# Merging a setup block of small filter weights into the first stage of an eight-core, four-layer kernel, with its loads on two queues

## The chip, the cores and the metric

The kernel runs on all 8 NeuronCores of one Trainium2 chip, with two of the 16 images on each core and no exchange between cores. The metric is device time in microseconds (us) of the slowest core. Each core has a matrix engine (TensorE, PE in the profile), VectorE (DVE), ScalarE (ACT), GpSimd (POOL), and the queue engine SyncE (SP). DMAs can be issued by SP and by ACT.

## What is computed

Four residual layers on an image of 96 x 32 x 32. Only the first two matter here.

```python
x = x + L0(gn(x))   # per channel a small net 1-3-3-3-1, softplus of the matrices, tanh of the factors
x = x + L1(gn(x))   # long convolution by FFT; its 55x55 filter comes from a network:
h = sin(f1 * (W1 @ z + b1)); h = sin(f2 * (W2 @ h + b2)); k = W3 @ h
k = k * (exp(-distance * |deltas|) + shift)
x = x + L2(gn(x))   # a state-space scan over 1024 pixels
x = x + L3(gn(x))   # 5x5 filters that depend on the pixel
```

`gn` is a group norm over groups of 3 channels.

## The kernel before

The program has three blocks one behind the other, with a barrier between them: `setup`, `stage_a` (layers 0 and 1) and `stage_c` (layers 2 and 3).

**`setup`** loads the parameters of layer 0 (`pm`, `pf`, `pb`, `mask`), then `x[0]` and eight tensors for the filter network (`MLP_LOADS`), all on SP's queue. DVE and ACT compute the softplus of `pm` (absolute value, Exp, Ln, two corrections), ACT also the tanh of `pf`. DVE spreads the results into block-diagonal weights `w2u`, `w3`, `w4` and `w2`. PE makes three tiny products in turn, whose sums with the biases are the offsets `c2`, `c3`, `c4`.

**`stage_a`** works in turns. Turn -1 prepares image 0 and makes the filter of layer 1, turn 0 runs the 12 units of image 0's layer 0, turn 1 those of image 1, and so on. In turn -1:

- PE `layer_product(0)`: `W1 @ z` into two banks (400 and 384 columns).
- ACT `network`: for each layer, the scale and bias of both parts (Identity, line 847), then Sin of both parts (line 851). Between the two layers it takes Exp of `decay` (128 x 2640) and of `alog`.
- DVE `angles(layer)`: six linked instructions for each of the two parts (lines 561 to 568), which bring the angles into the range of Sin. `signs()` first makes `sir` and `nabs`.
- POOL: `decay = dist * nabs` in one instruction over 128 x 2640 (line 774); after the Exp, `decay += shift` in one instruction of the same size (line 780); after that `wconv`, `bdt2`, `sel`, `nega` for layer 2.
- The group norm of image 0: statistics on DVE, `group_sums` on PE (line 922), `group_spread`, `guard` (641), `rsqrt` on POOL (769), `normalise` on DVE (646). SP then copies the normalised image with 15 DMAs into the tiles from which layer 0 reads (`spread`, lines 747 and 749).
- PE `taps_product` (972), 8 banks, and DVE `taps` (578), which multiplies each bank by `decay` into `kt`. PE then waits for the last of them and begins turn 0 with its first `second(0)` (line 902).

Each engine runs its instructions in the order in which the code is written. The order of the DVE's pieces of turn -1 is set by the loop over `k`: norm statistics at k = 0, `group_spread` and `angles(0)` at k = 1, `guard` at k = 2, `normalise`, `angles(1)` and `taps` at k = 3.

Of the kernel before, what the change touches and what calls it, by code (L numbers as in the profile page):

```python
# [24 lines left out]
F32 = mybir.dt.float32  # L25
# [11 lines left out]
G3 = 3  # L37
# [7 lines left out]
KK = 55  # L45
# [70 lines left out]
MLP_LOADS = ("gavg", "z4", "w1t", "w2t", "w3t", "sir", "dsh", "dist")  # L116
PREPARED_LOADS = ("alog", "cw", "win", "sel_f", "perd")
SPECTRUM_LOADS = ("eye", "fkv", "fku")
REST_LOADS = ("fxj", "fxi", "finv", "fout", "eye128", "inside", "ysel", "biasc", "wz", "wbc", "dd", "wout", "filt")
# [101 lines left out]
def setup(nc, env, I):  # L221

    with ExitStack() as ctx:
        tiles = Arena(env["late"], env["a_from"])

        def sb(name, shape):
            return tiles.take(shape)

        def sem(name):
            return ctx.enter_context(nc.semaphore(name))  # L230

        pm = sb("pm", [128, 36])
        pf = sb("pf", [C, 9])
        tf = env["tanh_f"]
        pb = sb("pb", [C, 10])
        mask = sb("mask", [128, 32])
        sp_t = sb("sp_t", [128, 4, 36])
        msp = sb("msp", [128, 36])
        lin = sb("lin", [128, 3, 9])
        w2u = sb("w2u", [C, G3, C])  # L240
        bank = [ctx.enter_context(nc.psum_tensor(f"setup_bank{i}", [128, 512], F32)) for i in range(3)]

        loaded = sem("setup_loaded")
        dve = sem("setup_dve")
        act = sem("setup_act")
        pe = sem("setup_pe")
        loads = [(pm, "pm"), (pf, "pf"), (pb, "pb"), (mask, "mask")]
        block = ctx.enter_context(nc.Block())
        n_loads = 16 * len(loads)
        marks = {}  # L250

        @block.vector
        def _(v):
            ch = Chain(v, dve)
            v.wait_ge(loaded, n_loads)

            ch.link(nc.vector.scalar_tensor_tensor(out=sp_t[:, 0, :], in0=pm[:], scalar=-1.0, in1=pm[:], op0=ALU.mult, op1=ALU.max))
            marks["abs"] = ch.n
            v.wait_ge(act, 1)
            ch.link(nc.vector.tensor_scalar(sp_t[:, 2, :], sp_t[:, 1, :], 1.0, -1.0, ALU.add, ALU.add))  # L260
            ch.link(nc.vector.tensor_tensor(sp_t[:, 2, :], sp_t[:, 1, :], sp_t[:, 2, :], ALU.subtract))
            v.wait_ge(act, 2)
            ch.link(nc.vector.tensor_tensor(sp_t[:, 2, :], sp_t[:, 2, :], sp_t[:, 3, :], ALU.add))
            ch.link(nc.vector.scalar_tensor_tensor(out=msp[:], in0=pm[:], scalar=0.0, in1=sp_t[:, 2, :],
                                                   op0=ALU.max, op1=ALU.add))

            nc.vector.tensor_copy(env["m0"][:], msp[0:C, 0:3])
            for side, half in ((0, -0.5), (1, 0.5)):
                last = nc.vector.scalar_tensor_tensor(out=env["c1"][:, :, side], in0=msp[0:C, 0:3], scalar=half,
                                                      in1=pb[:, 0:3], op0=ALU.mult, op1=ALU.add)  # L270
            ch.link(last)

            def blocks(dst, rows, values, n):

                return nc.vector.tensor_tensor(dst, mask[rows].unsqueeze(1).broadcast_to([rows.stop - rows.start, n, 32]),
                                               values.unsqueeze(2).broadcast_to([rows.stop - rows.start, n, 32]), ALU.mult)

            main, r = slice(0, C), slice(C, 128)
            blocks(w2u[:].rearrange("p s (o c) -> p (s o) c", c=32), main, msp[main, 3:12], 9)
            blocks(env["w3"][:].rearrange("p s (o c) -> p (s o) c", c=32), main, msp[main, 12:21], 9)  # L280
            ch.link(blocks(env["w4"][:], main, msp[main, 21:24], 3))
            marks["w_ready"] = ch.n


            m1x = msp[r, 0:27].rearrange("p (s q o) -> p s q o", s=3, q=3)
            m0x = msp[r, 27:36].rearrange("p (s o) -> p s o", s=3)
            for s in range(G3):
                last = nc.vector.tensor_tensor(lin[r, :, 3 * s:3 * s + 3].rearrange("p o q -> p q o"), m1x[:, s],
                                               m0x[:, s].unsqueeze(1).broadcast_to([32, 3, 3]), ALU.mult)
            ch.link(last)  # L290
            ch.link(nc.vector.tensor_tensor(lin[r, 0, :], lin[r, 0, :], lin[r, 1, :], ALU.add))
            ch.link(nc.vector.tensor_tensor(lin[r, 0, :], lin[r, 0, :], lin[r, 2, :], ALU.add))
            blocks(env["w2"][r].rearrange("p s (o c) -> p (s o) c", c=32), r, lin[r, 0, :], 9)
            v.wait_ge(act, 3)
            ch.link(nc.vector.tensor_tensor(env["w2"][0:C], w2u[:], tf[:, 0:3].unsqueeze(2).broadcast_to([C, G3, C]), ALU.mult))

            for n, (dst, col) in enumerate((("c2", 3), ("c3", 6))):
                v.wait_ge(pe, n + 1)
                ch.link(nc.vector.tensor_tensor(env[dst][:], bank[n][0:C, 0:6].rearrange("p (s q) -> p s q", q=2),
                                                pb[:, col:col + 3].unsqueeze(2).broadcast_to([C, G3, 2]), ALU.add))  # L300
                marks[dst] = ch.n
            v.wait_ge(pe, 3)
            ch.link(nc.vector.tensor_scalar(env["c4"][:], bank[2][0:C, 0:2], pb[:, 9:10], None, ALU.add))

        @block.scalar
        def _(a):
            a.wait_ge(dve, marks["abs"])
            nc.scalar.activation(sp_t[:, 1, :], sp_t[:, 0, :], ACT.Exp, scale=-1.0).then_inc(act, 1)
            a.wait_ge(act, 1)
            nc.scalar.activation(sp_t[:, 3, :], sp_t[:, 1, :], ACT.Ln, bias=1.0).then_inc(act, 1)  # L310
            a.wait_ge(loaded, n_loads)
            nc.scalar.activation(tf[:], pf[:], ACT.Tanh).then_inc(act, 1)

        @block.tensor
        def _(t):
            t.wait_ge(dve, marks["w_ready"])
            for s in range(G3):
                mm = nc.tensor.matmul(bank[0][0:C, 2 * s:2 * s + 2], w2u[:, s, :], env["c1"][:, s, :], start=True, stop=True)
            mm.then_inc(pe, 1)
            t.wait_ge(dve, marks["c2"])  # L320
            for s in range(G3):
                mm = nc.tensor.matmul(bank[1][0:C, 2 * s:2 * s + 2], env["w3"][:, s, :], env["c2"][:, s, :], start=True, stop=True)
            mm.then_inc(pe, 1)
            t.wait_ge(dve, marks["c3"])
            for s in range(G3):
# [52 lines left out]
def stage_a(nc, env, I):  # L378

    with ExitStack() as ctx:  # L380
# [157 lines left out]
        def _(v):  # L538
            def turn(b, par, front=False, units=False, tail=False):
# [41 lines left out]
                if b < 0:  # L581
                    signs()
# [1779 lines left out]
```

## Time and profile before

| | |
|---|---|
| device time, 3 runs | 494.32 us median (494.06 to 495.14) |
| profiled execution | 495.07 us, span 493.3 us on core 6 |
| spans of the 8 cores | 489.6 to 493.3 us |
| busy on core 6 | DVE 77%, PE 75%, ACT 44%, POOL 42% of the span |
| start of `stage_a`'s first product on PE | 13.51 us |
| start of turn 0's first product on PE | 48.78 us |
| start of `stage_c` (POOL's first instruction in it) | 160.6 us |

The profile names each instruction by its line and engine. "granted clock" (PEclk) is the share of 2.4 GHz that TensorE had: 1.00 is 2.4 GHz, 0.50 is 1.2 GHz.

### The profile page before, as it was taken

The page shows a single profiled execution, that of the slowest core. Times are in us where ns is not written, and L with a number is a line of the kernel's source. Part 1 is how long each engine was busy: PE and PEld are TensorE (multiplying, and loading weights), DVE is VectorE, ACT ScalarE, POOL GpSimd, SP SyncE. Part 2 cuts the span into 40 slices and gives each one's busy share as a digit, 9 for nine tenths or more (in the row PEclk, how much of TensorE's full clock was granted, in tenths as well). Part 3 has the DMA queues.
Part 4 walks back from the last instruction along what each step waited for, and adds up shares of the span by engine and source line. Part 5 has one row for each costly group of instructions (what it writes and reads, how often), then busy time and mean ns, then how long its engine had stood idle before and what let it go on. Part 6 is the DMA issues. An engine that isn't in the chain of part 4 may idle for free.

```text
span 493.3 us, 4431 instructions; the slowest of 8 cores (489.6 to 493.3 us)
## 1 busy us (share of the span) xinstructions
PE 370.8 (75%) x1354; PEld 160.9 (33%) x1354; DVE 378.6 (77%) x460; ACT 214.6 (44%) x281; POOL 204.7 (42%) x320
## 2 busy tenths in 40 slices
PE   1417999978795987686498853779547998688886
PEld 1107543223231522232133211223124553235543
DVE  3766677778887403959997989879998999844994
ACT  3253688956510526247925883265932222011000
POOL 0461000100100000069589897184766999990000
PEclk9855799979978598595879976557767799799999
DMA  3770051400000001796279582592585962000600
GB/s 84 159 166 6 0 123 38 116 2 0 0 0 0 3 0 27 169 225 155 65 180 237 143 191 53 124 252 73 123 209 141 244 156 52 1 0 23 200 0 32
DMA packets 17344, 46.53 MB, mean 94 GB/s; under 512 B 5115, under 2 KB 6841, under 8 KB 17197
## 3 DMA queue, kind: packets, MB, share of 16 engines
q1 hardware_dynamic: 17321, 46.26, 39.1%
q8 instruction: 11, 0.18, 0.2%
q14 instruction: 12, 0.10, 0.1%
HBM read 30.45 MB, written 2.62 MB: 67 GB/s over the span
## 4 chain that ended last, share of the span: by engine, by line
PE 27%; DVE 24%; issue 6%; ACT 4%; DMA 2%; POOL 2%; SPq 1%; DVEq 0%; ACTq 0%; POOLq 0%
DVE delta_rows L2024 9%; PE spare L1677 6%; PE ysum L1581 4%; PE spare L1531 3%; PE spare L1592 3%; DVE late L1304 3%; PE ysum L1677 3%; DVE late L1368 3%; PE delta_rows L1696 2%; DMA late<-du_scratch 2%; DVE late L2024 1%; ACT delta_rows L1840 1%; DVE early L2049 1%; PE delta_rows L153 1%; DVE early L2055 1%
## 5 line engine op out<-in xcount | busy, mean ns | idle before, releaser
L1346 POOL TENSOR_TENSOR late<-late,early 128x256 f32<-128x256 f32 x192 | 124.5, 682 | 67.5 <-DMA late<-du_scratch 67.5
L1840 ACT ACTIVATE delta_rows<-delta_rows,w_nega 128x1024 f32<-128x1024 f32 x48 | 52.2, 1087 | 111.3 <-PE delta_rows L1696 111.2
L2024 DVE TENSOR_TENSOR_SCAN delta_rows<-delta_rows,late 128x1024 f32<-128x1024 f32 x38 | 86.9, 2288 | 15.5 <-ACT delta_rows L1840 9.3
L1696 PE MATMUL delta_rows<-dstk,w_sel 96*128 96x512 f32 x96 | 45.7, 562 | 40.7 <-DVE late L1368 31.7
L1368 DVE TENSOR_TENSOR late<-delta_rows,early 128x1024 f32<-128x1024 f32 x38 | 46.5, 1224 | 1.2
L1696 PEld LDWEIGHTS delta_rows<-dstk,w_sel 96*128 96x128 f32 x96 | 18.6, 229 | 74.7 <-DVE late L1368 41.1
L1368 POOL TENSOR_TENSOR late<-late,early 128x256 f32<-128x256 f32 x40 | 31.6, 820 | 26.8 <-DVE late L2024 26.8
L1581 PE MATMUL ysum<-late,w_ysel 128*32 128x512 f32 x192 | 42.6, 799 | 0.0
L1677 PE MATMUL spare<-late,w_eye 128*128 128x384 f32 x100 | 37.1, 517 | 4.5 <-POOL late L1304 4.3
L1304 DVE TENSOR_TENSOR late<-late 128x768 f32<-128x768 f32 x35 | 33.2, 990 | 0.0
L769 POOL TENSOR_TENSOR late<-late 96x1 f32<-96x1 f32 x4 | 2.2, 554 | 74.4 <-DVE late L641 74.4
L1304 POOL TENSOR_TENSOR late<-late 128x192 f32<-128x192 f32 x60 | 29.3, 519 | 3.9 <-DVE late L2129 3.9
L589 DVE SCALAR_TENSOR_TENSOR early<-early,late,h 96x512 f32<-96x512 f32 x24 | 17.7, 738 | 16.3 <-ACT early L816 16.2
L902 PE MATMUL h<-early,late 128*96 128x512 f32 x48 | 28.8, 685 | 0.6 <-DVE late L578 0.6
L1677 PE MATMUL ysum<-late,w_eye 128*128 128x384 f32 x76 | 26.0, 493 | 4.0 <-DVE late L2082 4.0
L909 PE MATMUL h<-early,late 96*96 96x512 f32 x48 | 26.7, 638 | 2.6 <-DVE early L589 2.6
L1677 PEld LDWEIGHTS spare<-late,w_eye 128*128 128x128 f32 x100 | 19.7, 201 | 18.0 <-POOL late L1304 5.2
L816 ACT ACTIVATE early<-h,late 96x512 f32<-96x512 f32 x24 | 16.3, 678 | 15.5 <-PE h L902 15.3
L2024 DVE TENSOR_TENSOR_SCAN late<-delta_rows,late 128x1024 f32<-128x1024 f32 x10 | 22.8, 2277 | 0.0
L597 DVE SCALAR_TENSOR_TENSOR late<-t,late,h 96x512 f32<-96x512 f32 x24 | 17.7, 739 | 2.6 <-ACT t L823 2.4
L514 POOL TENSOR_TENSOR late<-late 96x512 f32<-96x512 f32 x2 | 2.5, 1272 | 40.6 <-ACT late L837 40.6
L823 ACT ACTIVATE t<-h,late 96x512 f32<-96x512 f32 x24 | 16.3, 678 | 6.9 <-PE h L909 6.6
(266 smaller groups left out, 637.6 us busy)
## 6 DMA issues: line engine op xcount, KB each, us to landing
late<-du_scratch SPq DMA_DIRECT2D x48, 512.0 KB, 8.7
dstk<-early SPq DMA_DIRECT2D x16, 192.0 KB, 3.9
early<-late SPq DMA_DIRECT2D x21, 128.0 KB, 2.3
late<-late SPq DMA_DIRECT2D x4, 567.0 KB
early<-bc_scratch SPq DMA_DIRECT2D x4, 512.0 KB, 6.7
late<-late SPq DMA_DIRECT2D x4, 504.0 KB, 5.1
du_scratch<-early SPq DMA_DIRECT2D x4, 384.0 KB, 3.4
late<-late SPq DMA_DIRECT2D x2, 697.5 KB, 7.0
```

What stands on the lines that cost most here:

```text
L589: nc.vector.scalar_tensor_tensor(out=u2[k % 2][:], in0=t2[k % 2][:], scalar=env["tanh_f"][:, 3 + s:4 + s], in1=h2[k % 2][0:C], op0=ALU.mul ...
L597: nc.vector.scalar_tensor_tensor(out=u3[k % 6][:], in0=t3[k % 2][:], scalar=env["tanh_f"][:, 6 + s:7 + s], in1=h3[k % 2][:], op0=ALU.mult, ...
L902: nc.tensor.matmul(h2[k % 2][0:C], env["w2"][:, s, :], tin[par][side][:, s, half(h)], start=True, stop=True).then_inc(s_h2.sem, 1)
L909: nc.tensor.matmul(h3[k % 2][:], env["w3"][:, s, :], u2[k % 2][:], start=True, stop=True).then_inc(s_h3.sem, 1)
L1304: last = engine.tensor_tensor(tapped[(d * TAPS + n) % NP][:].rearrange("p (s h g) -> p s h g", s=SB, h=HEADS)[:, s:s + rows], xs[:, dj, di ...
L1346: last = engine.tensor_tensor(tile(b, q)[:, part], tile(b, q)[:, part], bst[par][:, part], ALU.mult)
L1368: last = engine.tensor_tensor(tile(img, q)[:, part], state(img, q)[:, part], cst[par][:, part], ALU.mult)
L1581: mm = nc.tensor.matmul(py[p, half(h)], env["ysel"][:, g % 4, :], tile(b, 3 * r + i)[:, half(h)], start=False, stop=(g % 4 == 3))
L1677: mm = nc.tensor.matmul(inv_sum(d, k), env["eye128"][:], tapped[(d * TAPS + n) % NP][:, k * SB * C // 2:(k + 1) * SB * C // 2], start=Fals ...
L1696: mm = nc.tensor.matmul(pd[q % 2][:, half(h)], sel, dstk[j][:, half(h)], start=True, stop=True)
L1840: nc.scalar.activation(pd[q % 2][:], pd[q % 2][:], ACT.Exp, scale=env["nega"][:, c * NG + g:c * NG + g + 1]).then_inc(s_da.sem, 1)
L2024: nc.vector.tensor_tensor_scan(state(img, q)[:], pd[q % 2][:], tile(img, q)[:], 0.0, ALU.mult, ALU.add).then_inc(s_h.sem, 1)
```

## The change

- The block `setup` is gone. Its work stands in turn -1 of `stage_a`, its small tiles are in free columns of the network's tiles, and its three tiny products go to free columns of a logit bank.
- Loads. ACT's queue issues `dsh`, `dist`, `z4`, `w1t`, `sir`, `alog`; SP's issues `pm`, `x[0]`, `pf`, `pb`, `mask`, `gavg`, `w2t`, `w3t`, the spectrum's three and five transforms. `x[1]`, `cw`, `win`, `sel`, `perd` and the other eight are issued in turn 0, behind the 15 copies of image 0.
- DVE runs turn -1 from one list, below.
- Both passes over `decay` on POOL are cut into 8 instructions of 128 x 330 each.
- ACT takes Exp of `decay` and `alog` between the first layer's Identity and its Sin, and the tanh of `pf` after the second layer's Sin. ACT and PE wait for the mark `filters`, behind DVE's `second_weights()`, before the first units.

```diff
-DVE, ACT, PE and SP of the block setup(nc, env, I)
...
+                if b < 0:
+                    decay_rates()
+                    absolute()
+                    v.wait_ge(x_in[f], 16)
+                    gn_statistics(nc, fc, g0, x[f], st0)
+                    softplus()
+                    group_spread(fc, g0, f, st0)
+                    phases()
+                    filter_blocks()
+                    guard(g0, f, st0)
+                    linear_blocks()
+                    normalise(g0, f, xg[:], x[f][:], st0).then_inc(g0["normed"].sem, 1)
+                    angles(0, 0)
+                    offset(0)
+                    angles(0, 1)
+                    offset(1)
+                    angles(1, 0)
+                    offset(2)
+                    angles(1, 1)
+                    taps()
+                    second_weights()
...
-                    nc.gpsimd.tensor_tensor(decay[:], dist, mlp["nabs"].unsqueeze(2).broadcast_to([128, CH, KK]), ALU.mult).then_inc(s_decay, 1)
+                    for c in decay_parts():
+                        dist = mlp["dist"].unsqueeze(1).broadcast_to([128, CH // DECAY_PARTS, KK])
+                        nc.gpsimd.tensor_tensor(decay[:, c], dist, mlp["nabs"][:, c].unsqueeze(2).broadcast_to([128, CH // DECAY_PARTS, KK]), ALU.mult).then_inc(s_decay, 1)
...
+                    for name in DECAY_LOADS:
+                        a.dma_start(mlp[name], I[name]).then_inc(decay_loaded, 16)
+                    for name in MLP_LOADS:
+                        a.dma_start(mlp[name], I[name]).then_inc(mlp_loaded, 16)
+                    filters()
+                    angles(0)
+                    a.wait_ge(s_decay, DECAY_PARTS)
+                    nc.scalar.activation(decay[:], decay[:], ACT.Exp).then_inc(s_exp, 1)
+                    a.wait_ge(mlp_loaded, 16 * len(MLP_LOADS))
+                    nc.scalar.activation(mlp["alog"], mlp["alog"], ACT.Exp).then_inc(s_exp, 1)
+                    sines(0)
+                    angles(1)
+                    sines(1)
+                    a.wait_ge(filter_loaded, 16 * 4)
+                    nc.scalar.activation(tf[:], pf[:], ACT.Tanh).then_inc(s_filter_act, 1)
+                    a.wait_ge(s_mlp_dve, marks["filters"])
...
                 if b < 0:
                     layer_product(0)
+                    group_sums(g0, 0, st0, "rows", 0, 12, "mean")
+                    group_sums(g0, 0, st0, "spread", 1, 16, "var")
+                    offset(0)
+                    layer_product(1)
+                    taps_product()
+
+                    t.wait_ge(s_mlp_dve, marks["filters"])
```

On DVE, in the first turn of `stage_a`, from the last instruction of `group_spread` on, before the change (561 to 568 are `angles`, 641 `guard`, 646 `normalise`):

```order
L635 SCALAR_TENSOR_TENSOR late<-late 96x1
L561 TENSOR_SCALAR early<-early 128x400
L562 TENSOR_SCALAR early<-early 128x400
L567 SCALAR_TENSOR_TENSOR early<-early 128x400 x3
L568 TENSOR_SCALAR early<-early 128x400
L561 TENSOR_SCALAR early<-early 128x384
L562 TENSOR_SCALAR early<-early 128x384
L567 SCALAR_TENSOR_TENSOR early<-early 128x384 x3
L568 TENSOR_SCALAR early<-early 128x384
L641 TENSOR_SCALAR late<-spectrum_bank 96x1
L646 TENSOR_SCALAR late<-x_0,late 96x1024
```

The same engine after the change, from the start of `filter_blocks` (497 to 490, 96 partitions), through `guard` (619), `linear_blocks` (513 to 490, 32 partitions) and `normalise` (624) to the first two of `angles` (542, 543):

```order
L497 COPY late<-early 96x3
L499 SCALAR_TENSOR_TENSOR late<-early,late 96x3 x2
L490 TENSOR_TENSOR late<-late,early 96x288 x2
L490 TENSOR_TENSOR late<-late,early 96x96
L619 TENSOR_SCALAR late<-spectrum_bank 96x1
L513 TENSOR_TENSOR early<-early 32x3x3 x3
L516 TENSOR_TENSOR early<-early 32x9
L517 TENSOR_TENSOR early<-early 32x9
L490 TENSOR_TENSOR late<-late,early 32x288
L624 TENSOR_SCALAR late<-x_0,late 96x1024
L542 TENSOR_SCALAR early<-early 128x400
L543 TENSOR_SCALAR early<-early 128x400
```

`guard` and `normalise` moved ahead of the angles, and the filter's weights, formerly in a block of their own, stand ahead of them too.

On ACT, the network before the change (847 is Identity, 851 Sin, 855 and 857 the two Exp):

```order
L847 ACTIVATE early<-spectrum_bank,early 128x400
L847 ACTIVATE early<-h_0,early 128x384
L851 ACT_TABLE_LOAD
L851 ACTIVATE early<-early 128x400
L851 ACTIVATE early<-early 128x384
L855 ACT_TABLE_LOAD
L855 ACTIVATE late<-late 128x2640
L857 ACTIVATE early<-early 128x24
L847 ACTIVATE early<-h_1,early 128x400
L847 ACTIVATE early<-h_0,early 128x384
L851 ACT_TABLE_LOAD
L851 ACTIVATE early<-early 128x400
```

And after it (857 is Identity, 875 and 877 the two Exp, 864 Sin):

```order
L857 ACTIVATE early<-spectrum_bank,early 128x400
L857 ACTIVATE early<-h_0,early 128x384
L875 ACT_TABLE_LOAD
L875 ACTIVATE late<-late 128x2640
L877 ACTIVATE early<-early 128x24
L864 ACT_TABLE_LOAD
L864 ACTIVATE early<-early 128x400
L864 ACTIVATE early<-early 128x384
L857 ACTIVATE early<-h_1,early 128x400
L857 ACTIVATE early<-h_0,early 128x384
L864 ACTIVATE early<-early 128x400
L864 ACTIVATE early<-early 128x384
```

Exp moved from between the layers to between the Identity and the Sin of the first one, and one table load is gone.

## Rows read from the trace of the kernel before

**Rows 1.** The page's first line: span, and the range over the cores.

```profile
span 493.3 us, 4431 instructions; the slowest of 8 cores (489.6 to 493.3 us)
```

**Rows 2.** First start of line 902 (min/median/max ns, first and last start), core 4.

```profile
L902 PE MATMUL h<-early,late x48: 590/592/1166, 48.3 to 123.9; 128*96 128x512 f32 x48
```

**Rows 3.** `stage_c`'s first instruction on POOL, core 4, then core 6.

```profile
L1902 POOL MEMSET early<- x1: 97/97/97, 157.2 to 157.2; 96x1 f32 x1
L1902 POOL MEMSET early<- x1: 96/96/96, 160.6 to 160.6; 96x1 f32 x1
```

**Rows 4.** Windows of core 6: PE, PEld, DVE, ACT, POOL busy, clock, DMA share, GB/s.

```profile
3.80:8.10 4.30, 0.00 (x0) 0.00 (x0) 1.45 (x9) 2.81 (x4) 0.00 (x0) 1.00 0.81 208
48.78:54.60 5.82, 5.82 (x13) 3.29 (x14) 2.94 (x8) 1.74 (x3) 0.00 (x0) 0.50 0.00 0
```

**Rows 5.** Timeline to 15 us: start us, us, engine, what.

```profile
0.74 0.39 SPq L332 DMA_DIRECT2D late<-in_pm  x1
...
2.59 0.43 SPq L333 DMA_DIRECT2D x<-in_x  x1
...
6.37 0.43 SPq L335 DMA_DIRECT2D early<-in_dist  x1
...
7.60 0.17 DVE L267 COPY late<-late 96x3 f32<-96x3 f32 x1
...
7.93 0.99 DVE L275 TENSOR_TENSOR late<-late 96x288 f32<-96x288 f32 x3
...
9.73 0.45 DVE L275 TENSOR_TENSOR late<-late 32x288 f32<-32x288 f32 x1
...
13.51 1.56 PE L955 MATMUL spectrum_bank<-early 32*32 32x400 f32 x8 [0.88 <-PEq L223]
```

**Rows 6.** The last load of `setup`: KB, us from issue to landing.

```profile
early<-in_dist SPq DMA_DIRECT2D x1, 27.5 KB, 3.4
```

**Rows 7.** Timeline, 14 to 49 us.

```profile
14.26 4.61 POOL L774 TENSOR_TENSOR late<-early 128x2640 f32<-128x2640 f32 x1 [0.25 <-DVE early L552]
...
17.05 1.83 DVE L635 SCALAR_TENSOR_TENSOR late<-late 96x1 f32<-96x1 f32 x1
...
18.81 0.35 DVE L561 TENSOR_SCALAR early<-early 128x400 f32<-128x400 f32 x1
...
25.61 0.81 DVE L646 TENSOR_SCALAR late<-x,late 96x1024 f32<-96x1024 f32 x1 [0.66 <-POOL late L769]
...
26.63 2.40 ACT L855 ACTIVATE late<-late 128x2640 f32<-128x2640 f32 x1
...
29.11 4.61 POOL L780 TENSOR_TENSOR late<-late,early 128x2640 f32<-128x2640 f32 x1 [3.53 <-ACT late L855]
...
29.75 4.20 DVE L561 TENSOR_SCALAR early<-early 128x400 f32<-128x400 f32 x1 [3.33 <-ACT early L847]
...
33.68 3.14 POOL L784 TENSOR_TENSOR w_wconv<-early 96x192 f32<-96x192 f32 x4
...
34.65 2.60 DVE L567 SCALAR_TENSOR_TENSOR early<-early 128x400 f32<-128x400 f32 x3
...
37.28 1.00 DVE L568 TENSOR_SCALAR early<-early 128x400 f32<-128x400 f32 x1
...
43.12 1.52 ACT L808 ACTIVATE early<-early,late 96x512 f32<-96x512 f32 x2
...
48.27 0.46 DVE L578 TENSOR_TENSOR late<-h,late 128x288 f32<-128x288 f32 x1 [0.39 <-PE h L972]
...
48.78 2.02 PE L902 MATMUL h<-early,late 128*96 128x512 f32 x2 [0.56 <-DVE late L578]
```

**Rows 8.** POOL's line 1346 and line 567 of DVE: ns min/median/max, first and last start.

```profile
L1346 POOL TENSOR_TENSOR late<-late,early x192: 627/637/1620, 211.6 to 431.7; 128x256 f32<-128x256 f32 x192
L567 DVE SCALAR_TENSOR_TENSOR early<-early x12: 557/567/844, 19.6 to 40.3; 128x400 f32<-128x400 f32 x6, 128x384 f32<-128x384 f32 x6
```

**Rows 9.** SP's copies of the normalised image 1, timeline.

```profile
64.89 2.58 SPq L747 DMA_DIRECT2D rep<-late  x3
```

More of the change, by code:

```diff
@@ L112, in link @@
         self.wait()
-MLP_LOADS = ("gavg", "z4", "w1t", "w2t", "w3t", "sir", "dsh", "dist")
-PREPARED_LOADS = ("alog", "cw", "win", "sel_f", "perd")
+DECAY_LOADS = ("dsh", "dist")
+MLP_LOADS = ("z4", "w1t", "sir", "alog")
+MORE_LOADS = ("gavg", "w2t", "w3t")
+PREPARED_LOADS = ("cw", "win", "sel_f", "perd")
 SPECTRUM_LOADS = ("eye", "fkv", "fku")
-REST_LOADS = ("fxj", "fxi", "finv", "fout", "eye128", "inside", "ysel", "biasc", "wz", "wbc", "dd", "wout", "filt")
+FIRST_REST = ("fxj", "fxi", "finv", "fout", "eye128")
+REST_LOADS = FIRST_REST + ("inside", "ysel", "biasc", "wz", "wbc", "dd", "wout", "filt")
 XJ, INV = CH8 // 2, CG // 8
@@ L218, in take @@
         return tile.rearrange(f"p ({' '.join(names)}) -> p {' '.join(names)}", **dict(zip(names, shape[1:])))
[L221 to L325, printed above, removed]
-                mm = nc.tensor.matmul(bank[2][32 * s:32 * s + 32, 0:2], env["w4"][:, s, :], env["c3"][:, s, :], start=True, stop=True)
-            mm.then_inc(pe, 1)
-        @block.sync
-        def _(sp):
-            for dst, src in loads:
-                sp.dma_start(dst[:], I[src]).then_inc(loaded, 16)
-            sp.dma_start(env["x2"][0][:], I["x"][0]).then_inc(env["x_in"][0], 16)
-            for name in MLP_LOADS:
-                sp.dma_start(env[name][:] if name == "gavg" else mlp_tiles(env)[name], I[name]).then_inc(env["mlp_loaded"], 16)
@@ new lines, in sines @@
+                def sines(layer):
+                    for i, cols in enumerate(MLP_PARTS):
+                        a.wait_ge(s_mlp_dve, marks[f"angle{layer}{i}"])
+                        nc.scalar.activation(mlp["hid"][:, cols], mlp["ang"][:, cols], ACT.Sin).then_inc(s_mlp_act, 1)
+                def network():
+                    for name in DECAY_LOADS:
[14 more added lines that the diff above has]
+                    a.wait_ge(s_mlp_dve, marks["filters"])
@@ L957, in layer_product, with offset @@
                         mm.then_inc(s_mlp_pe, 1)
+                        if layer:
+                            offset(i + 1)
+                def offset(n):
+                    t.wait_ge(s_mlp_dve, marks[("w2u", "offset0", "offset1")[n]])
+                    if n == 0:
+                        t.wait_ge(s_mlp_dve, marks["w4"])
+                    w, c = ((w2u, "c1"), (env["w3"], "c2"), (env["w4"], "c3"))[n]
+                    for s in range(G3):
+                        dst = offsets[n][:, 2 * s:2 * s + 2] if n < 2 else offsets[2][32 * s:32 * s + 32, 0:2]
+                        mm = nc.tensor.matmul(dst, w[:, s, :], env[c][:, s, :], start=True, stop=True)
+                    mm.then_inc(s_filter_pe, 1)
                 def taps_product():
```

184 lines of the change are left out of this document (126 added, 58 removed).

## The prediction

> **What bounds the kernel now.** I read the page's first line, then windows, the timeline and the DMA view up to 50 us, and two marks further back on several cores. The chain of waits starts in the block for layers 2 and 3, so what an earlier start is worth must be shown another way. The last block's first instruction is at 157.2 us on core 4 and at 160.6 us on core 6 [rows 3], and their spans are the two ends of the range, 489.6 and 493.3 [rows 1]. What remains is 332.4 us on the one and 332.7 us on the other. An earlier start of 3.4 us reached the end whole. So the question is only when turn 0 begins.
>
> Everything ahead of turn 0 is one dependent chain. The timeline shows `setup` from 0.74 to about 13 us; `stage_a`'s first product starts at 13.51 [rows 5], although the last of its loads was issued at 6.37 [rows 5] and landed 3.4 us later [rows 6], at 9.8. From that product to turn 0's first, at 48.78 [rows 7], are 35.3 us. In them DVE's angles are the chain, and twice POOL's long instruction holds DVE up. Line 635, on one column, takes 1.83 us and ends at 18.88, where POOL's 4.61 us from 14.26 end. Line 561, which takes 0.35 us at 18.81, takes 4.20 us at 29.75, where POOL's second pass runs from 29.11 to 33.72 [rows 7]. After that POOL's four short instructions stretch three of line 567 to 2.60 us [rows 7], against a median of 0.567 each [rows 8].
>
> **The change, part by part.** I call T the start of the first product and work out T, then turn 0's start.
>
> *The front.* The product needs pm, x, pf, pb, mask, gavg, w2t, w3t on one queue and dsh, dist, z4, w1t, sir, alog on the other, 1,023 KB together (their shapes at 4 bytes). SP issues one DMA per 0.47 us (12 steps from 0.74 to 6.37 [rows 5]). `x` now is the second, at 1.2 us instead of 2.59. The stream ran at 208 GB/s from 3.8 us on [rows 4], 1.2 us behind the issue of `x`; now from 2.4 us. 1,023 KB at 208 GB/s are 4.9 us, so 7.3; the 158 KB of eye, fkv, fku beside them cost up to 0.8. I take T = 8.2, with 0.1 for the landing. Bounds: 7.4 without the share of the others, and 9.8, when the loads landed before. The parameters of layer 0 land later than before (mask stands behind `x`, about 7.2), and Exp, table load, Ln and the softplus end near 10; they are hidden behind the product, whose result DVE sees only at T + 3.5. The six issues on ACT end near 3.6 and its table load near 5, both before `pm` is needed. POOL's first pass, 8 x 0.75 from about 4.2, is over at 10.2 and so touches none of what follows. DVE's norm statistics end near 9 and are covered likewise.
>
> *DVE ahead of the angles.* Line 635 came 3.54 us after the product's start [rows 5, 7] and comes at T + 3.5 again, now without its stall. With itself and the two small instructions of `phases` it is T + 4.1. `filter_blocks` took 7.60 to 8.92, 1.3 us [rows 5]; `guard` 0.2; `linear_blocks` 8.92 to 10.18, 1.3 us [rows 5]; `normalise` 0.81 [rows 7]. The angles start at T + 7.75, against 5.3 us behind the product before (18.81): a loss of 2.4. POOL's rsqrt stands behind its first pass, which is over, and is covered by `linear_blocks`.
>
> *First layer's angles.* A part is three instructions of 0.36 and three of 0.567 with gaps of 0.04, 3.0 us; both and the small `offset(0)` 6.2. ACT has `sir` at T + 4.1, two Identity of 0.65, a table load of 1.28 as elsewhere, and Exp of 2.40 [rows 7]: POOL's second pass starts at T + 9.2, in the middle of the angles. What does one of its pieces cost? Line 1346 takes 0.63 us for 256 columns [rows 8] and line 774 4.61 for 2640 [rows 7]: 1.67 ns a column, so 0.75 for 330 columns and 0.52 for 192. Beside POOL's four of 192 columns the three of line 567 took 2.60 instead of 1.70, 0.30 us more each, 0.22 less than the POOL instruction. A piece of 330 then costs 0.53, eight cost 4.2. DVE and POOL taking turns need 8 x 1.1 = 8.8 us, to T + 18.0; the angles end at T + 18.1, so all eight fall on DVE. Cutting the pass does not save this stall, it only moves it one layer ahead. Bounds: 0.30 each as measured, 2.4, and the whole 0.75, 6.0.
>
> The Trainium skill, *SBUF — State Buffer*, section "Who interferes with whom", says of the pair of ports shared by GpSimd and VectorE that the one that comes second fully blocks until the other's instruction is done. Read strictly, each of the eight pieces costs its full length, and turn 0 would start 1.8 us later than in my sum. The trace agrees with the rule for the long passes (line 561's end behind POOL's), and for the short ones only partly, 0.30 of 0.52.
>
> *Between the layers.* Before, ACT did a table load, 2.40 us of Exp and another small one here. Now Sin (0.55) and Identity (0.65) follow: angles of the second layer from T + 19.35. *Second layer.* No pass of POOL is left; its `wconv` waits for loads that SP issues behind the 15 copies (normalise ends at T + 7.75 = 16, copies to 25.5, then five issues and about 5 us), near 33 us, when only the last two or three instructions of the second part run. The first part ends at T + 22.35. *Taps.* From the end of the first part (37.28 + 1.00 = 38.28) to the last tap (48.27 + 0.46 = 48.73) were 10.45 us [rows 7], set by PE's eight banks: T + 32.8. *Tail.* New on the path: `second_weights`, 0.45 like line 275 of the same size [rows 5], then ACT's first tanh, half of 1.52 [rows 7], which was done at 43.9 before, with hops 1.35. Its tanh of `pf` is covered by the taps. PE starts turn 0 at **T + 34.2**, against 35.3 before.
>
> *Costed at nothing.* The offsets' three products on PE lie between products that wait for Sin. `x[1]` lands near 31 and is wanted by DVE behind 42. `prepared` is full near 36; the copies of image 1 that wait for it stood at 64.89 [rows 9] and come at about 58, so it has over 20 us to spare; if POOL were later than that, each us would count.
>
> **Sum.** Turn 0 starts at 8.2 + 34.2 = 42.4 instead of 48.78: 6.4 us earlier, 5.3 from the front and 1.1 inside the stage. Turn 0 itself has the same order. The profiled execution took 495.07, so 488.7; the median of the runs is 0.75 below that execution: **487.9**.
>
> **Rivals.**
>
> *Loads and lock at their dear ends.* Two queues share the stream and the last tensor lands at 9.8 (1.6 later), and each piece blocks fully (1.8): gain 3.0, 491.3. For it: the DMA engines were 0.81 busy already [rows 4]. Against: 13 issues no longer stand in a row. Chance 0.15 for a gain of 1 to 4.7.
>
> *The lock is cheap.* A piece costs 0.30 (1.8 less), loads at 7.6: gain 8.8, 485.5. For it: the 0.30 is the only one measured with short pieces. Against: those were shorter. Chance 0.07.
>
> *Slower: the clock.* Core 4 went from its first line 902 at 48.3 [rows 2] to the last block at 157.2 in 108.9 us; core 6 needed 111.8 and had a granted clock of 0.50, 1.2 GHz, for the first 5.8 of them [rows 4]. That is 0.5 us lost for each us at 1.2 GHz. If turn 0 now ran at 1.2 GHz for more than 13 us longer, all would be eaten; at 20 us longer the time is 487.9 + 10 = 497.9. For it: core 6 is at the low clock before turn 0, and so it will be again. Against: the same dense products lifted it in 5.8 us. Chance 0.04.
>
> *No change.* The clock takes just about the gain, 12 to 14 us longer at 1.2 GHz, or the chain in turn 0 waits for a late `prepared` by as much: 494.3. Chance 0.04.
>
> **Numbers.** My forecast, a gain of 4.7 to 8.1 us, has 0.70. The range, 485.8 to 491.3, is from the cheap lock with T near 8 to the first rival. 0.2% is 1.0 us, about what this measurement can tell from no change. Faster 0.92, same 0.04, slower 0.04.
>
> **What would show it.** The first product at 8.2 (7.4 to 9.8). Line 542 at T + 7.75. POOL's second pass from T + 9.2 in eight pieces that alternate with lines 543 to 549, and those some 0.5 us longer each. No POOL beside the first part of the second layer. Line 928 at 42.4, and the last block 6.4 us earlier on core 6, at 154.2. I would be wrong if PE waits for a load well past 10 us, if the softplus or the statistics reach DVE's `group_spread` late, or if turn 0 grows by more than 1 us.

## The result, and the profile after

| | before | changed |
|---|---|---|
| device time, first comparison | 494.32 us (median; 494.06 to 495.14, 3 runs) | 488.47 us (486.98 to 489.47, 4 runs) |
| ratio, 95% interval | | 0.9875 (0.9835 to 0.9915) |
| second comparison, with the experiments | 494.60 us (median of 9) | 489.18 us (487.88 to 489.49, 5 runs); 0.9885 (0.9866 to 0.9904) |

Two of all the executions fell into a slow state and are left out of the times here: one of the kernel before in the first comparison (512.73 us), and the profiled one of run 12 (486.65 us, die 0 over 1% behind die 1), of which only marks within single cores are used. The changed kernel is 5.9 us faster by the first comparison and 5.4 by the second. The prediction was 487.9, a gain of 6.4.

The profiled execution of the changed kernel took 487.66 us. The page's first line answers to [rows 1]:

```profile
span 485.9 us, 4432 instructions; the slowest of 8 cores (481.3 to 485.9 us)
```

To see where the time came from I cut each core's span at three marks, as the prediction does: T, the first product of `stage_a` (line 955 before, 982 now); S, the first product of turn 0 (902, 928); C, POOL's first instruction of `stage_c` (1902, 1946). Means over the eight cores of one profile, in us:

| | T | S - T | C - S | end - C |
|---|---|---|---|---|
| before | 13.44 | 35.26 | 111.2 | 332.2 |
| forecast | 8.2 | 34.2 | as before | as before |
| changed | 9.53 (8.8 to 10.3) | 32.66 (32.5 to 32.9) | 109.7 (107.0 to 111.8) | 331.5 |

POOL's first instruction of `stage_c` on core 1, the slowest, and on core 6, the fastest (min/median/max ns, first and last start), which answers to [rows 3]:

```profile
L1946 POOL MEMSET early<- x1: 95/95/95, 153.4 to 153.4; 96x1 f32 x1
L1946 POOL MEMSET early<- x1: 95/95/95, 149.7 to 149.7; 96x1 f32 x1
```

These two started turn 0 at 41.6 and 42.7 us; the core that started later is 3.7 us earlier here. S comes 6.5 us earlier on the mean, where 6.4 were forecast, but not by the forecast's terms: 3.9 from the front instead of 5.3, and 2.6 from inside the stage instead of 1.1. The cores' ends come 8.7 us earlier on the mean; the other 2.2 us (1.5 in C - S, 0.7 behind C) were not forecast.

The front, from the timeline of core 1 (start, duration, engine, line), which answers to [rows 5]:

```profile
1.18 0.46 ACTq L869 DMA_DIRECT2D early<-in_dist  x1
1.20 0.41 SPq L726 DMA_DIRECT2D x<-in_x  x1
...
3.11 0.45 ACTq L871 DMA_DIRECT2D early<-in_alog  x1
...
3.99 0.43 SPq L730 DMA_DIRECT2D early<-in_w3t  x1
...
6.11 0.21 DVE L461 SCALAR_TENSOR_TENSOR early<-early 128x48 f32<-128x48 f32 x1 [6.11 <-DMA early<-in_dist]
...
6.46 5.62 POOL L778 TENSOR_TENSOR late<-early 128x330 f32<-128x330 f32 x8 [5.20 <-DVE early L461]
...
8.17 0.48 DVE L475 SCALAR_TENSOR_TENSOR early<-late 128x36 f32<-128x36 f32 x1 [1.86 <-DMA late<-in_mask]
...
9.05 1.55 PE L982 MATMUL spectrum_bank<-early 32*32 32x400 f32 x8 [9.05 <-DMA early<-in_w3t]
...
11.48 0.66 DVE L484 TENSOR_TENSOR early<-early 128x36 f32<-128x36 f32 x1
```

The last needed loads are issued at 3.11 and 3.99 us. DVE waits for `dist` until 6.11, so POOL's first pass starts at 6.46 instead of the 4.2 I had, and its last pieces stretch the softplus (0.66 for line 484). That costs little: line 613, the last of `group_spread`, starts 3.6 us behind the product on this core (12.66) and 3.7 on the mean of all, against 3.5 before. Why the product waits so long stands in the DMA view to 10 us (KB, median us from issue to landing), beside the 3.4 us of [rows 6]:

```profile
early<-in_z ACTq DMA_DIRECT2D x1, 392.0 KB, 5.3
x<-in_x SPq DMA_DIRECT2D x1, 384.0 KB, 4.7
...
early<-in_w3t SPq DMA_DIRECT2D x1, 48.0 KB, 4.9
...
early<-in_dist ACTq DMA_DIRECT2D x1, 27.5 KB, 4.9
...
late<-in_mask SPq DMA_DIRECT2D x1, 16.0 KB, 5.5
...
early<-in_alog ACTq DMA_DIRECT2D x1, 12.0 KB, 5.5
```

With two queues open the transfers shown take 4.7 to 5.5 us from issue to landing, also `alog` with its 12 KB; on core 5, where T is 10.31, `w3t` takes 6.2 and `alog` 6.7. The stage, on the same core, beside [rows 7]:

```profile
15.67 2.40 ACT L875 ACTIVATE late<-late 128x2640 f32<-128x2640 f32 x1
16.34 0.36 DVE L542 TENSOR_SCALAR early<-early 128x400 f32<-128x400 f32 x1
...
17.14 2.21 DVE L548 SCALAR_TENSOR_TENSOR early<-early 128x400 f32<-128x400 f32 x3
...
18.15 7.27 POOL L785 TENSOR_TENSOR late<-late,early 128x330 f32<-128x330 f32 x8 [3.21 <-ACT late L875]
...
19.39 0.79 DVE L549 TENSOR_SCALAR early<-early 128x400 f32<-128x400 f32 x1
...
21.83 3.00 DVE L548 SCALAR_TENSOR_TENSOR early<-early 128x384 f32<-128x384 f32 x3
...
24.86 0.78 DVE L549 TENSOR_SCALAR early<-early 128x384 f32<-128x384 f32 x1
...
26.81 0.37 DVE L542 TENSOR_SCALAR early<-early 128x400 f32<-128x400 f32 x1 [0.97 <-ACT early L857]
...
29.44 0.37 DVE L549 TENSOR_SCALAR early<-early 128x400 f32<-128x400 f32 x1
...
32.78 2.24 POOL L789 TENSOR_TENSOR w_wconv<-early 96x192 f32<-96x192 f32 x4 [7.35 <-DMA w_perd<-in_perd]
```

POOL's second pass lasts 7.27 us in its eight pieces, 0.91 each, and DVE's instructions alternate with them: line 549 takes 0.79 instead of 0.37, the three of line 548 take 3.00 instead of 1.75. The end of the stage:

```profile
39.79 0.46 DVE L559 TENSOR_TENSOR late<-h,late 128x288 f32<-128x288 f32 x1 [0.39 <-PE h L1014]
...
41.60 1.99 PE L928 MATMUL h<-early,late 128*96 128x512 f32 x2 [1.86 <-ACT early L813]
```

From the first part's end (29.81) to the last tap (40.25) are 10.44 us, from there to turn 0's first product 1.35.

### The profile page after: what moved, and what is told of

Its sections match the earlier page's. It is cut to its first block, busy times and chain, and to the rows that moved or that the text cites. A ratio compares the mean times of both kernels' runs of the same rounds, so it can differ in the third digit from the quotient of the medians.

```text
span 485.9 us, 4432 instructions; the slowest of 8 cores (481.3 to 485.9 us)
## 1 busy us (share of the span) xinstructions
PE 371.2 (76%) x1354; PEld 161.5 (33%) x1354; DVE 375.4 (77%) x460; ACT 212.2 (44%) x279; POOL 207.8 (43%) x334
## 4 chain that ended last, share of the span: by engine, by line
PE 25%; DVE 25%; issue 6%; DMA 4%; ACT 4%; POOL 2%; SPq 1%; DVEq 0%; ACTq 0%; POOLq 0%
DVE delta_rows L2068 9%; PE spare L1721 6%; PE ysum L1625 4%; PE spare L1575 4%; DMA late<-du_scratch 4%; PE spare L1636 3%; DVE late L1348 3%; PE ysum L1721 3%; DVE late L1412 2%; PE delta_rows L1740 2%; DVE late L2068 1%; ACT delta_rows L1884 1%; DVE early L2093 1%; POOL late L1390 1%; DVE early L2099 1%
## 5 line engine op out<-in xcount | busy, mean ns | idle before, releaser
L1740 PE MATMUL delta_rows<-dstk,w_sel 96*128 96x512 f32 x96 | 46.2, 568 | 40.2 <-DVE late L1412 31.5
L821 ACT ACTIVATE early<-h,late 96x512 f32<-96x512 f32 x24 | 16.3, 679 | 10.8 <-PE h L928 10.6
```

The costliest lines, as they stand in the source:

```text
L1740: mm = nc.tensor.matmul(pd[q % 2][:, half(h)], sel, dstk[j][:, half(h)], start=True, stop=True)
```

## The experiments

Twelve kernels in three groups; in each the kernel before ran on the same chip: 495.08 us for the first four, 494.95 for the next four, 494.60 for the last. A single time is told as one. T and S - T are means over eight cores of one profile, and steadier than the time; still, in the ten profiles whose loads are those of the changed kernel T lies between 9.5 and 10.0, 9.7 on the mean.

**1. The passes whole.**

```diff
-DECAY_PARTS = 8
+DECAY_PARTS = 1
```

> The changed kernel with both passes over decay in one instruction each again. I measure from the first product to turn 0's first product, 32.5 to 32.9 us on all eight cores of the changed kernel. Chain theory: the first pass (from about 6.5 to 11.1) now holds the first DVE instruction of the softplus for its whole length, so group_spread comes 1.2 us later, and the second holds DVE for 4.6 us instead of the 3.4 us that the eight pieces cost: 2.4 us longer, about 35. Rival: the pieces only move the stall about, as my prediction had it for the second pass: within 0.5 us.

493.33 us, one run. S - T is 34.75 against 32.66. On core 7:

```profile
20.02 6.09 DVE L548 SCALAR_TENSOR_TENSOR early<-early 128x400 f32<-128x400 f32 x3
...
21.04 4.64 POOL L785 TENSOR_TENSOR late<-late,early 128x2640 f32<-128x2640 f32 x1 [3.21 <-ACT late L875]
```

One of the three instructions of line 548 is held until POOL's whole pass is over: 6.09 us instead of 1.79. The pieces are worth 2.1 us here, and the theory of the chain holds. About half belongs to each pass: the angles start at T + 8.5 instead of T + 7.4, behind the first pass, and from there to the end of the first layer's angles are 10.3 us instead of 9.3, beside the second.

**2. All loads on one queue.**

```diff
+                    for name in DECAY_LOADS:
+                        sp.dma_start(mlp[name], I[name]).then_inc(decay_loaded, 16)
                     sp.dma_start(x[0][:], I["x"][0]).then_inc(x_in[0], 16)
...
-                    for name in MLP_LOADS:
-                        a.dma_start(mlp[name], I[name]).then_inc(mlp_loaded, 16)
```

> The changed kernel with all loads on SP's queue, in the order pm, dsh, dist, x, pf, pb, mask, z4, w1t, sir, alog, gavg, w2t, w3t. The first product starts at 8.8 to 10.3 us over the cores of the changed kernel. Issue theory: the 14th issue stands at 6.9 us and lands 3.4 us later, so it starts near 10.3, about 0.8 us later than the mean of 9.5. Stream theory: the DMA engines' rate sets it, and it stays at 9.5 within 0.3.

489.12 us, one run; T is 10.31 (9.9 to 10.6), 0.8 later than in the first profile of the changed kernel and 0.6 later than the mean of the ten. The second queue gives 0.6 to 0.8 of the front's 3.9; the other 3 us or so come with the merge itself (no barrier, no block ahead, fewer loads ahead), which I did not take apart.

**3. Exp of the decay between the layers, as before the change.**

```diff
                     angles(0)
+                    sines(0)
                     a.wait_ge(s_decay, DECAY_PARTS)
...
-                    sines(0)
                     angles(1)
```

> The changed kernel with Exp of decay and of alog between the two layers again, as before the change. Chain theory: the first layer loses its 3.4 us of stalls, the second gets them, and 3.9 us of table load and Exp come between: 36.5 us from the first product to turn 0 instead of 32.6. Rival (ACT is hidden either way): within 0.5 us.

489.97 us, one run. S - T is 35.81: having Exp early is worth 3.1 us, less than the 3.8 expected. In its timeline the first part of the second layer ends at 32.58 on core 1, and the stalls that fall on the second part lie beside PE's first banks of taps.

**4. No second pass (the shift is left out of the filter).**

```diff
-                    for c in decay_parts():
-                        shift = mlp["dsh"][:, CH:2 * CH][:, c]...
-                        nc.gpsimd.tensor_tensor(decay[:, c], decay[:, c], shift, ALU.add).then_inc(s_decay, 1)
```

> The changed kernel without POOL's second pass: the shift is not added to decay, so the filter is another one. It measures what that pass costs DVE. From the rows 3.4 us: 29.2 us from the first product to turn 0. By the strict rule of my prediction (each piece blocks for its full length) 6 us or more, 26.6. If another chain lies just under DVE's (ACT's table load for Sin ends at 19.5), less than 2 us.

486.29 us, one run; S - T is 29.73. The pass in pieces costs 2.9 us. DVE's stalls in the timeline sum to 3.3, and without the pass the last tap ends 3.2 us earlier; 0.3 of that is lost again between the last tap and turn 0, 1.6 us here instead of 1.35, by a wait that I did not trace.

**5. The norm's last steps behind the first layer's angles.**

```diff
-                    guard(g0, f, st0)
-                    linear_blocks()
-                    normalise(g0, f, xg[:], x[f][:], st0).then_inc(g0["normed"].sem, 1)
                     angles(0, 0)
...
                     angles(0, 1)
+                    guard(g0, f, st0)
+                    linear_blocks()
+                    normalise(g0, f, xg[:], x[f][:], st0).then_inc(g0["normed"].sem, 1)
```

> The changed kernel with guard, linear_blocks and normalise behind the first layer's angles on DVE. Chain theory: the angles start 2.1 us earlier and meet no pass of POOL, whose second pass now waits for rsqrt and with it for guard; the same instructions and the stalls come behind them, partly in the 1 us in which DVE waits between the layers: about 1.1 us shorter, 31.5 us from the first product to turn 0. Rival: the copies of image 0, now 7 us later, reach ACT's first tanh too late, or the loads behind them hold up turn 0: longer than 32.6.

491.73 us, one run; S - T is 34.38, where 31.5 was expected. The theory fell by one DVE instruction:

```profile
20.64 6.21 DVE L513 TENSOR_TENSOR early<-early 32x9 f32<-32x9 f32 x3
...
21.21 5.60 POOL L785 TENSOR_TENSOR late<-late,early 128x330 f32<-128x330 f32 x8
```

Two of the three 32x9 operations take 0.1 us, the third 6.03 (6.024 to 6.027 on all eight cores): it waits while POOL does all eight pieces back to back, 0.70 each. Here POOL and DVE did not take turns. The operation's size alone does not do it: in the next run the same line gets through beside POOL's `wconv`, though that is another POOL instruction than the pieces.

**6. Late blocks.** `linear_blocks` behind tap 1 and `second_weights` behind tap 4, where DVE waits for PE anyway.

```diff
                         mark(f"taps{n}")
+                        if n == 1:
+                            linear_blocks()
+                        if n == 4:
+                            second_weights()
...
-                    linear_blocks()
-                    second_weights()
...
-                    t.wait_ge(s_mlp_dve, marks["filters"])
+                    t.wait_ge(s_mlp_dve, marks["taps7"])
```

> The changed kernel with linear_blocks behind the second tap and second_weights behind the fifth, in the time in which DVE waits for PE's banks; ACT's first tanh then no longer waits for the last tap. Chain theory: 0.6 us ahead of the angles (rsqrt on POOL then binds normalise) and 1.3 us at the end: 30.7 us from the first product to turn 0. Rival: the two delay the taps themselves, and at least half is lost.

486.17 us, one run; S - T is 30.31, 2.35 less. Of this 0.7 us lie ahead of the angles, 0.4 in the first layer's, and 1.3 behind the last tap. On core 1, beside POOL's four of `wconv`, the three of line 513 take 0.91 in all:

```profile
33.99 2.24 POOL L791 TENSOR_TENSOR w_wconv<-early 96x192 f32<-96x192 f32 x4 [7.37 <-DMA w_perd<-in_perd]
...
34.27 0.91 DVE L513 TENSOR_TENSOR early<-early 32x9 f32<-32x9 f32 x3
...
40.69 2.02 PE L930 MATMUL h<-early,late 128*96 128x512 f32 x2 [0.56 <-DVE late L559]
```

**7. SP waits for the needed loads before it issues the spectrum's.**

```diff
+                    sp.wait_ge(more_loaded, 16 * len(MORE_LOADS))
                     for name in SPECTRUM_LOADS:
```

> The changed kernel, in which SP issues eye, fkv, fku and the transforms only when gavg, w2t and w3t have landed. Stream theory: the 14 tensors no longer share the DMA engines, and the first product starts about 0.7 us earlier than the 8.8 to 10.3 of the changed kernel. Issue theory: no change within 0.2 us, since the last one is set by its own issue and landing.

487.73 us, one run; T is 9.38 (8.5 to 10.2), 0.15 less than 9.53 and 0.3 less than the mean of the ten, where 0.7 were expected of the stream. The 488 KB behind (the rows of the spectrum's loads in the DMA view) hold up the ones ahead by 0.3 us at most. With nothing behind them, this run also shows when the needed bytes are through: the last traffic ends between 7.5 and 8.9 us over the cores, and the product starts 1.0 to 1.6 us later.

**8. The pieces alone, in the kernel before.**

```diff
-                    nc.gpsimd.tensor_tensor(decay[:], decay[:], shift, ALU.add).then_inc(s_decay, 1)
+                    for i in range(8):
+                        c = slice(6 * i, 6 * i + 6)
+                        nc.gpsimd.tensor_tensor(decay[:, c], decay[:, c], shift[:, c], ALU.add).then_inc(s_decay, 1)
```

(and the first pass likewise)

> The kernel before with both passes over decay in eight pieces, nothing else changed. 35.3 us from the first product to turn 0 before. The pieces move the stalls: line 635's shrinks by about 1.1 us, the first layer's angles get about 1.7 us of new ones, the second layer's 5.6 us become about 5: 34.8 us, within 0.7. Rival (short instructions let DVE through): 33 us or less.

490.91 us, one run; T is 13.46, S - T is 32.36 instead of 35.26. Core 1:

```profile
16.96 0.76 DVE L635 SCALAR_TENSOR_TENSOR late<-late 96x1 f32<-96x1 f32 x1
...
29.19 7.14 POOL L784 TENSOR_TENSOR late<-late,early 128x330 f32<-128x330 f32 x8 [3.53 <-ACT late L859]
...
34.14 0.79 DVE L568 TENSOR_SCALAR early<-early 128x400 f32<-128x400 f32 x1
...
34.96 0.54 ACT L855 ACTIVATE early<-early 128x400 f32<-128x400 f32 x1 [3.30 <-DVE early L568]
...
36.59 2.55 DVE L567 SCALAR_TENSOR_TENSOR early<-early 128x384 f32<-128x384 f32 x3
...
39.84 0.51 DVE L578 TENSOR_TENSOR late<-h,late 128x336 f32<-128x336 f32 x1
```

The rival was right: the pieces alone give 2.9 us of the stage. Almost all of it is the second pass. Line 635 takes 0.76 instead of 1.83 [rows 7], and on the mean the angles start 1.2 us earlier, but the first layer's angles last 1.3 us longer beside the rest of the first pass: its stall only moved. The second pass no longer holds one instruction for 4.20 us; the first part of the layer ends at 34.93, against 38.28 in the kernel before [rows 7], and the rest of the stalls (line 567, 2.55) fall on the second part, which PE's taps cover.

**9 to 11. The clock's dips behind turn 0.** C - S scatters from 107.0 to 111.8 between cores. I split it at G, the group sums of turn 1 (about 57 us behind S). Over the 96 cores of the twelve profiles in which nothing fills the idle time ahead of G, the cores fall into groups. Where the granted clock is 0.50 for the 6 us behind G and dips again between 20 and 38 us behind it, C - G is 54.2 to 54.6; with the first dip only it is 52.6, with the second only 50.7 to 53.0 by its length. The first dip follows an idle time of 2.85 us. PE's timeline of the changed kernel on core 1:

```profile
94.96 1.02 PE L935 MATMUL h<-early,late 96*96 96x512 f32 x2
98.84 0.45 PE L948 MATMUL spectrum_bank<-late,w_gavg 96*96 96x1 f32 x2 [2.85 <-DVE late L250]
99.15 2.00 PE L928 MATMUL h<-early,late 128*96 128x512 f32 x2
```

and on core 5, where the same idle time was followed by no dip:

```profile
99.06 0.30 PE L948 MATMUL spectrum_bank<-late,w_gavg 96*96 96x1 f32 x2 [2.85 <-DVE late L250]
99.22 1.08 PE L928 MATMUL h<-early,late 128*96 128x512 f32 x2
```

Two products take 2.00 us at the lower level and 1.08 at the higher. Of the eight cores, eight had this dip in the profile of before (core 4 a shorter one), five and six in two profiles of the changed kernel.

Which cores have it goes with how early their clock rose in turn 0. The second pair of products there, core 5 and then core 1, whose turns 0 began at 43.11 and 41.60:

```profile
46.41 1.02 PE L928 MATMUL h<-early,late 128*96 128x512 f32 x2
45.09 1.91 PE L928 MATMUL h<-early,late 128*96 128x512 f32 x2
```

On 40 of the 96 cores the first product of turn 0 at 2.4 GHz came 3.2 to 4.2 us behind S: on all of them the two products behind G took 1.08 us, though on nine of them a shorter dip began within the 6 us, and C - S is 106.0 to 109.4. On the other 56 it came 4.3 to 7.6 us behind S: on 54 of them those two took 2.00 us, and C - S is 109.0 to 112.0. This was read from the traces and not tested by a run of its own: it tells the cores apart, and not why the clock falls. Three products into a free bank, whose results nobody reads, fill the idle time:

```diff
                         if units:
+                            for i in range(3):
+                                nc.tensor.matmul(kspare[0][0:C, 0:448], env["gavg"][:], kf[0][0:C]..., start=True, stop=True)
```

> The changed kernel with the linear blocks and the second layer's weights put behind taps 1 and 4 of the filter's loop on VectorE, and three products of 448 columns, whose results nobody reads, on TensorE ahead of the group sums of the convolution turns from the second on, where TensorE stood idle for 2.85 us. The late blocks give a stage of 30.3 us from the first product to turn 0, as in the run with them alone. Theory: the idle time ahead of the group sums is what the clock's first dip (granted 0.50 near 98 to 104 us) follows; without it that dip is gone on every core, and the stretch from turn 0 to stage_c is 109.4 us at most, where four cores of the changed kernel have 110.9 to 111.8: 484 us. Rival: the dip comes whatever TensorE does in that idle time, or somewhere later; the time is that of the late blocks alone, 486 us.

> The changed kernel as it is, beside the others on the same chip, to compare them directly. Both theories: 488.3 us (487.3 to 489.3); from the first product to turn 0 32.7 us, and from turn 0 to stage_c 107 to 112 us by how many of the clock's two dips a core has.

> The changed kernel with the three filling products alone. Theory of the idle time: stage of 32.7 us as before, first dip gone, turn 0 to stage_c 109 us instead of 111 to 112 on the cores that end last, 486.2 us. Rival: the dip comes anyway, 488.3 us.

Late blocks and filler: 484.01 us (483.24 to 484.25, 4 runs), 0.9779 (0.976 to 0.9798) of the kernel before. Changed kernel again: 489.18. Filler alone: 486.94 us (486.11 to 487.7, 4 runs), 0.9841 (0.9821 to 0.9861). Core 1 of the first:

```profile
93.68 2.42 PE L1051 MATMUL spectrum_bank<-late,w_gavg 96*96 96x448 f32 x6
96.60 0.33 PE L950 MATMUL spectrum_bank<-late,w_gavg 96*96 96x1 f32 x2 [0.50 <-DVE late L250]
96.80 1.08 PE L930 MATMUL h<-early,late 128*96 128x512 f32 x2
```

The first dip is gone on all 16 cores of the two profiles, those whose clock rose late among them, and C - G is 49.8 to 51.4 on 15 of them, 53.0 on the one with the longest second dip. With the second dip as before (mean granted clock 0.81 from 20 to 38 us behind G), 51.4 stands against 54.4: the first dip costs 3 us on a core that has it. With no second dip it is 52.6 against 49.8. C - S is at most 108.7 in the first kernel (111.8 in the changed kernel), and the time falls by 2.2 us with the filler alone, by 5.2 with both. The first expectation was met; the filler alone came out 0.7 us above the 486.2 expected of it, nearer to it than to the rival's 488.3. The second dip stays; I did not fill its place.

**12. A warm filter stage.** Ten products of 400 columns, whose results nobody reads, between the real ones.

```diff
+                def warm(n):
+                    for i in range(n):
+                        nc.tensor.matmul(mlp_bank[4][:, 0:400], mlp["z4"][:, 0:128], mlp["z4"][:, 0:400], start=True, stop=True)
```

> The changed kernel with ten products of 400 columns, whose results nobody reads, on TensorE in the idle stretches of the filter stage (three, five and two of them, between its layers and ahead of the taps). If they bring the granted clock to 1.00 ahead of turn 0 on all cores, two prices stand against each other. The price in my prediction's slower rival (0.5 us lost for each us at 1.2 GHz around turn 0's start) gives the cores that start cold 2.5 to 2.9 us between turn 0's first product and the second quarter of its work on GpSimd. The rows of that stretch, alike within 1.5 us on warm and cold cores, give at most 1 us, and a time within 1 us of the changed kernel's 488.3.

487.11 and 487.46 us, two runs, 0.9848 (0.9821 to 0.9875) of the kernel before; S - T is 31.76. The first taps and turn 0's first products in this kernel, core 1:

```profile
31.24 0.84 PE L1021 MATMUL h<-early 32*64 32x48 f32 x22 [1.63 <-ACT early L864]
...
41.04 1.99 PE L928 MATMUL h<-early,late 128*96 128x512 f32 x2 [1.86 <-ACT early L813]
```

and in run 10, the changed kernel again, on core 1:

```profile
31.41 1.41 PE L1014 MATMUL h<-early 32*64 32x48 f32 x22 [2.47 <-ACT early L864]
...
42.58 1.99 PE L928 MATMUL h<-early,late 128*96 128x512 f32 x2 [1.86 <-ACT early L813]
```

The 22 small products of the first bank take 0.84 us instead of 1.41, and turn 0 comes 0.8 us earlier; but between 32 and 36 us the clock fell, and turn 0's first two products take 1.99 us again, on all eight cores. So the question of this run, what a start of turn 0 at 2.4 GHz is worth, was not answered. The gain of 1.9 us on run 10 is more than the 1 us I allowed: beside the stage's 0.8, only three of eight cores have the first dip, and on seven the clock rose within 4.4 us of S, against four in each profile of the changed kernel. Whether the filler caused that or it was chance, one profile does not tell.

## Why the prediction was right, and where not

**Turn 0 starts 6.4 us earlier: right as a sum (6.5), by luck.** Two misses cancel, 1.3 us too much for the front and 1.5 too little inside the stage.

**T = 8.2: too early by 1.3.** The failed step is "with 0.1 for the landing". The stream did about what I said (1.36 to 1.50 MB had moved by 9.0 us; 208 GB/s from 2.4 us are 1.37), but I took the last bytes for the end: in run 7 the product starts 1.0 to 1.6 us behind them. On the cores with T near 10 the stream also dips near 3 to 4.5 us. The loads behind cost 0.3 us at most (run 7), and a single queue would cost 0.6 to 0.8 more (run 2); what holds the landing is open. T lay inside the bounds, 7.4 to 9.8, on the mean; on four cores it was 9.8 to 10.3.

**Line 542 at T + 7.75:** T + 7.4 on the mean. Right to half a us.

**"A piece of 330 then costs 0.53, eight cost 4.2":** 0.34 to 0.42 each, 3.3 together, 2.9 by run 4. All eight did fall on the first layer. The price, 0.30 beside pieces of 192 columns [rows 7, 8], grows less with the columns than I let it. These 0.9 us, with 0.3 ahead of the angles, are most of the 1.5 that the sum had too much inside the stage.

**"Cutting the pass does not save this stall, it only moves it one layer ahead": wrong for this pass, though no term of the sum rests on it.** In the new order the second pass in one piece costs 1.0 us more (half of run 1's 2.1), in the old order the cut of it is nearly all of the 2.9 us of run 8. I compared the sums of the stalls (4.2 against the 3.85 of line 561) and forgot what each falls on. A whole pass takes 3.9 to 4.3 us from one instruction on the chain (4.20 for 0.35 in [rows 7], 6.09 for 1.79 in run 1); pieces take 0.42 at most from each of eight, POOL runs on slower meanwhile (0.91 a piece beside DVE against 0.70 alone), and those that come once PE has work of its own are covered. Of the first pass the sentence is true in the old order (run 8). Line 635's stall I did count.

The Trainium skill, *SBUF — State Buffer*, section "Who interferes with whom", says of the pair of ports of VectorE and GpSimd that the one that comes second fully blocks. Run 1 agrees with it (6.09 us for 1.79 of work). Run 5 goes further: there DVE stayed blocked not over one instruction of POOL but over eight (6.03 us). Beside alternating pieces a DVE instruction lost 0.34 to 0.42 of the 0.91 us of a turn.

**What was taken from moving Exp and the blocks.** The pieces alone give a stage of 32.36, the whole change 32.66: the other edits give the stage nothing on balance. Exp ahead of the angles brings 3.1 in this order (run 3). `filter_blocks`, `linear_blocks` and `normalise` ahead of the angles and `second_weights` behind the taps cost about as much: the angles start 3.3 us later behind the first product than in run 8 and the tail is 1.3 longer, less the 1.3 of the first pass's stalls, which no longer fall on the angles. Run 6 gets 2.35 back by putting two of these four where DVE waits.

**Taps 10.45 and tail 1.35: right,** 10.44 and 1.35. **`wconv` at 33, no pass of POOL beside the second layer: right** (32.78).

**"The earlier start carries whole": right for the slowest cores, and it is not all.** From core 6 before to core 1 after, turn 0 starts 7.2 us earlier and the end comes 7.4 earlier. On the mean of the cores 6.5 became 8.7: C - S is 1.5 shorter, with fewer first dips, and end - C 0.7 (332.2, 331.5); whether the change or chance did that, one profile of each does not tell. Between S and C a core has 107 to 112 us, so a single core tells little: the last block on core 6 began at 149.7, where I had 154.2. My own evidence, cores 4 and 6 [rows 3], bears out the stretch behind C and says nothing of the one between S and C.

**The slower rival's price was read wrongly.** I took the granted clock of 0.50 on core 6 [rows 4] as what core 4 did not have. But core 4 too started turn 0 with two products in 2.02 us, as all eight cores did, though its column reads 1.00 there. By the durations its products came to 2.4 GHz 3.2 us behind S and core 6's 7.5, so the two are 4.3 us apart and not 5.8. Of the 2.9 us between them 1.3 lie ahead of G, 0.3 for each us, and 1.6 behind it, where core 4's first dip was shorter. G - S is 55.9 to 57.3 on every core of these kernels, so at most 1.4 us hang directly on when the clock rises; more hangs on it by way of the dip that goes with it. That the clock would now stay low for longer did not come: it rose 3.3 to 7.4 us behind S.

## What to carry to other kernels

Before pricing a stall of an engine by another's long instruction, ask which instruction of the chain it falls on and whether that one is covered; cut into pieces, the same work costs a part of it each time and can slide under cover. Put small independent blocks into the gaps where the engine waits for another, not ahead of the chain: here that was worth 2.35 us, about as much as the cut. And where cores of one program differ, align them at marks and look at product durations, not at the clock column alone, before giving a difference a cause: here a clock that rose later in turn 0 went with a dip some 50 us further on.

## What the runs showed of the hardware that I had not expected

- A DVE instruction on 32x9 elements waited 6.03 us through eight GpSimd instructions of 0.70 us back to back (run 5), while elsewhere the two engines took turns, 0.91 us a pair. What decides between the two is open.
- TensorE's clock falls to 1.2 GHz for about 6 us behind an idle time of 2.85 us on three to seven of eight cores that run the same instructions, and not on the others; filled to 0.50 us of idle time, on none of 16. It costs a core 3 us. The cores with it are those whose products first ran at 2.4 GHz 4.3 us or more behind turn 0's start (54 of 56), and none of the 40 where they did so within 4.2 us.
- A 12 KB load took 5.5 to 6.7 us to land with some 1 MB under way on two queues.
- The granted clock read 1.00 from the start of the trace on cores whose products ran at half that speed.
